# Second-layer attention: the order of two transposes and the next scores on TensorE

**Trace summary.** How to read it: one execution, slowest core, us unless ns; L and a number is a source line. 1 busy time by engine, 2 the same in 40 slices (tenths; PEclk the granted TensorE clock), 3 DMA queues, 4 the chain that set the end, 5 groups by cost and what they waited for, 6 DMA issues and landing times.

```text
span 519.6 us, 9688 instructions; the slowest of 8 cores (514.2 to 519.6 us)
## 1 busy us (share of the span) xinstructions
PE 491.9 (95%) x3308; PEld 421.7 (81%) x3308; DVE 417.6 (80%) x891; ACT 296.5 (57%) x813; POOL 341.4 (66%) x502
## 2 busy tenths in 40 slices
PE   9899899999999999999999999999999988979892
PEld 8688788888888888888888888889988966757671
DVE  2879989889979988978987987869878887766575
ACT  3478567657666766766756656621312876755600
POOL 0769989998999975964943951998577864172100
PEclk9999999999999999999999999999999998989999
DMA  7255131323123230230220220223131321010001
GB/s 154 105 160 173 52 112 62 103 81 107 56 70 117 80 100 25 80 100 3 84 79 2 82 81 1 81 83 103 75 101 49 103 71 53 1 43 2 1 1 40
DMA packets 13009, 37.36 MB, mean 72 GB/s; under 512 B 1824, under 2 KB 2080, under 8 KB 12832
## 3 DMA queue, kind: packets, MB, share of 16 engines
q1 hardware_dynamic: 12960, 36.73, 22.5%
HBM read 36.20 MB, written 0.52 MB: 71 GB/s over the span
## 4 chain that ended last, share of the span: by engine, by line
PE 76%; DVE 10%; ACT 5%; issue 3%; POOL 3%; DMA 2%; SPq 1%; DVEq 0%; POOLq 0%; ACTq 0%
PE bank L572 22%; PE bank L574 21%; PE bank L573 21%; PE bank L943 3%; PE bank L738 2%; DMA stage<-in_w_kv 2%; PE bank L931 1%; ACT probs L1331 1%; PE bank L962 1%; DVE newton L1690 1%; ACT probs L1195 1%; POOL wq_l L439 1%; ACT probs L1205 1%; DVE probs L1764 1%; DVE newton L1695 1%
## 5 line engine op out<-in xcount | busy, mean ns | idle before, releaser
L437 POOL CAST wq_h<-stage 128x256 fp32r<-128x256 f32 x92 | 52.4, 570 | 60.0 <-PE bank L574 49.7
L439 POOL TENSOR_TENSOR wo_l<-stage,wo_h 128x256 fp32r<-128x256 f32 x96 | 83.9, 874 | 7.7
L439 POOL TENSOR_TENSOR wq_l<-stage,wq_h 128x256 fp32r<-128x256 f32 x92 | 76.5, 832 | 7.4
L1149 ACT ACTIVATE work<-bank 64x512 f32<-64x512 f32 (+3 forms) x113 | 63.7, 569 | 26.8 <-PE bank L574 16.1
L572 PE MATMUL bank<-xT_h,wq_h 128*128 128x512 f32 (+1 forms) x200 | 72.2, 361 | 3.9 <-DVE wq_l L1476 1.7
L574 PE MATMUL bank<-xT_h,wq_l 128*128 128x512 f32 (+1 forms) x200 | 70.5, 352 | 0.0
L573 PE MATMUL bank<-xT_l,wq_h 128*128 128x512 f32 (+1 forms) x200 | 70.3, 352 | 0.0
L572 PE MATMUL bank<-wo_h,aT_hl 128*128 128x512 f32 x152 | 60.9, 400 | 2.1 <-DVE aT_hl L1476 1.2
L437 POOL CAST wo_h<-stage 128x256 fp32r<-128x256 f32 x96 | 58.2, 607 | 3.6 <-PE bank L574 3.6
L573 PE MATMUL bank<-wo_l,aT_hl 128*128 128x512 f32 x152 | 59.4, 391 | 0.0
L574 PE MATMUL bank<-wo_h,aT_hl 128*128 128x512 f32 x152 | 59.4, 391 | 0.0
(11 more groups left out here) (167 smaller groups left out, 1437.2 us busy)
## 6 DMA issues: line engine op xcount, KB each, us to landing
stage<-in_w_o SPq DMA_DIRECT2D x16, 512.0 KB, 3.6
stage<-in_w_q SPq DMA_DIRECT2D x14, 512.0 KB, 3.9
stage<-in_w_kv SPq DMA_DIRECT2D x16, 256.0 KB, 2.6
stage<-in_w_down SPq DMA_DIRECT2D x4, 512.0 KB, 3.7
probs<-in_xT SPq DMA_DIRECT2D x4, 256.0 KB, 5.7
stage<-in_w_q SPq DMA_DIRECT2D x4, 256.0 KB, 8.4
xn<-in_x SPq DMA_DIRECT2D x1, 1024.0 KB, 7.3
stage<-in_w_up0a SPq DMA_DIRECT2D x2, 512.0 KB, 4.1
```

Of the source, the lines that this page charges most:

```text
L437: nc.gpsimd.tensor_copy(w_h[key][:, piece], raw).then_inc(s_high, 1)
L439: last = nc.gpsimd.tensor_tensor(w_l[key][:, piece], raw, word(w_h[key][:, piece]), ALU.subtract)
L1149: return nc.scalar.activation(dst, src, ACT.Copy)
```

**Starting point.**

- median of 3 runs: 521.73 us (521.32 to 521.79)
- the profiled execution: time: 521.37 us
- its span, slowest core (core 4): 519.6 us
- spans of the cores: 514.2 to 519.6 us
- TensorE busy: 491.9 us (95%)
- VectorE busy: 417.6 us (80%)
- ScalarE busy: 296.5 us (57%)
- GpSimd busy: 341.4 us (66%)
- scores of the second attention (L931): first at 409.5 us, last at 481.1 us

**Task.**

```python
x = _layernorm(x + L0_attn(x));  x = _layernorm(x + L0_ffn(x))
# second layer, attention
qkv = x @ w_attn + b_attn                      # 512 -> 3 * 512
scores = einsum('bqhd,bkhd->bhqk', q, k) * SCALE + slopes * rel
attn = softmax(where(causal, scores, -inf))
out = einsum('bhqk,bkhd->bqhd', attn, v).reshape(B, S, 512) @ w_proj + b_proj
x = _layernorm(x + out)
x = _layernorm(x + L1_ffn(x))
```

**Modification.** In each of the twelve steps of the loop on TensorE, the scores of the next quad are issued behind the transposes of the first two units of the present quad, and not ahead of them. Nothing is added or removed, and the order on the other engines stays.

```diff
             for n in range(QUADS):
-                if n + 1 < QUADS:
-                    l1_scores(n + 1)
                 if n == 0:
                     pe.wait_ge(s1_v, 3)
                 l1_transposes(4 * n)
                 if n == 0:
                     pe.wait_ge(s1_qraw, 4)
                 l1_transposes(4 * n + 1)
+                if n + 1 < QUADS:
+                    l1_scores(n + 1)
```

**Effect.** Run time went up by 2.7%.

| | before | after |
|---|---|---|
| median | 521.76 us (521.32 to 522.22, 4 runs) | 535.52 us (534.6 to 538.14, 4 runs) |
| ratio | | 1.0272, 95% interval 1.0235 to 1.0309 |
| the profiled execution: time | 521.37 us | 535.29 us |
| its span, slowest core | 519.6 us (core 4) | 533.5 us (core 7) |

The change made the kernel 14.2 us slower by the ratio (2.72% of 521.76 us; the two medians differ by 13.8 us). The forecast of 526.0 us had the direction and less than a third of the size. In some executions the cores of one die show a lower granted clock and the time is longer (583.65 us in one of them, against 523.84 to 526.43 us in the other four of the same kernel); ratios and intervals in this document leave such executions out.

The account below looks back on a forecast made before the run. No engine is full for long; a chain of waits through all four engines bounds the second attention. Delays of 1.5, 1.1 and 1.4 us plus 0.3 us for the other hand-overs sum to +4.3 us: 526.0 us, range 521.6 to 530.0.

Parts of the forecast that it names:

- Scores later by the transposes' own time: Second attention, TensorE: two transposes, 0.82 us for six tiles, precede the scores, so a quad's masks start at least 0.82 us later.
- The waits for the copies: Second attention: with transposes next, TensorE waits for copies emptying the transpose banks, an estimated 0.5 to 0.7 us a quad.
- The three hand-overs on the path: Scores at 439.53, 451.67 and 460.92 us delay the projection, keys' low parts and feed-forward input: about +1.4, +1.5, +1.1 us.
- The 1.5 us: Scores at 451.67 us: masks, a layernorm and the keys' low parts follow, for which TensorE's transposes wait; about +1.5 us.
- The other eight hand-overs: Remaining quads of the second attention: slack or ScalarE's exponentials in the path, transposes also earlier; 0.3 us allowed for all.
- The way to the other side: ScalarE's 11.0 us of waits for transposes shrink, 0.3 us in each of ten quads: about 518.7 us; faster given 0.12.

**Why the prediction had the direction right and the size wrong.**

The second attention's loop takes twelve steps; a step works on a quad, which is four units of a pair of heads each. By the hand-over of a quad is meant the place where its scores follow on TensorE the work for the quad before it; there are eleven.

**The main cause.** Before the change the next quad's scores stood between the last transposes of one quad and the first of the next, and they filled the time in which VectorE or ScalarE empties the transpose banks. Now they stand behind transposes that cannot start until those banks are empty, and in no step of the kernel after did they start ahead of them; the masks, exponentials and later steps start later with them. Shown: with the old order and only the wait for the emptied banks put ahead of the scores, the kernel took 1.17% longer (0.48 to 1.87%, +6.1 us); with all waits of the two transposes there, and no transpose moved, 1.95% (1.68 to 2.22%, +10.2 us) of the 2.72% that the change costs. In the traces of these two kernels the second attention was 7.5 and 9.8 us longer as the mean of the eight cores, with the change 14.0 us. With only the wait for the exponentials ahead of the scores the time did not change (ratio 0.9997).

**Scores later by the transposes' own time: there, but the smaller part.** The prediction put at least 0.82 us of transposes ahead of the scores first and the waits second. With one transpose instead of two ahead of the scores the kernel still lost 12.3 us of 14.2. What is left of the loss without the waits is about 4 us, by subtraction. In the traces of the eight cores 2.6 of the 4.2 us that are left there are TensorE's busy time, which the clock lengthens (below).

**The waits for the copies: about right for a quad.** An estimated 0.5 to 0.7 us a quad. In the trace after, TensorE waits 8.8 us in eleven waits for copies that empty a bank, and 1.4 us in two before. Ten of the eleven, 8.0 us, stand ahead of scores, 0.8 us each.

**The three hand-overs on the path: about right as a sum, and in part by luck.** The prediction named the scores of quads 5, 7 and 8, at 1.4, 1.5 and 1.1 us. The masks of these quads lagged by a further 0.5, 1.1 and 2.5 us in the trace, 4.1 us against 4.0 us. Their shares were off, and lag in a trace is not yet loss at the end: with the new order in the steps that issue the scores of quads 1, 4 and 8 alone, a lag that grew by 6.4 us left 3.8 us in the measured time. The 1.5 us leaned on TensorE's wait for the keys' low parts, read as 7.4 us in four waits. That row counts each wait twice, for the weight load and for the matmul: the matmuls waited 3.4 us in two, of which one, 1.81 us, lies behind these scores; it became 2.61 us.

**The other eight hand-overs at 0.3 us for all: the step that failed.** It took slack and ScalarE's exponentials to hide nearly everything there. But at seven of these eight TensorE now waits for the emptying of a bank ahead of the scores, 6.3 us in seven waits, against 1.8 us at the three that were named; at the eighth, that of quad 1, it waits 1.65 us for the values where it waited 0.79 us. With the new order left out of the steps for quads 1, 4 and 8 (two of these eight and one of the named three), the kernel still lost 11.1 us, and with it in those three steps alone 3.8 us: both parts agree with about 1.3 us for each of eleven. In the trace, the masks of the eight other quads lagged by a further 7.8 us. Why slack did not hide it is read from the program and was not tested by itself: the masks of a quad need its scores, the next scores now need the copies, and VectorE does 21 of the 48 copies, in turn with its masks. Each delay therefore comes round again as the next step's delay. With every step in the new order the lag never fell from one quad to the next; with three steps alone, the old-order steps behind them gave 0.7 and 1.6 us back.

**The way to the other side: a small part of it came.** It was that ScalarE waits less for the transposes, which come earlier, for 0.3 us in each of ten quads. ScalarE does wait less for transposes (20.6 us before, 19.8 us after, of which the larger part fell from 11.0 to 9.0 us), but it now waits 13.8 us for masks where it waited 0.8 us.

**Not in the sum at all: the clock.** TensorE's busy time in the second attention grew by 3.1 us on the slowest cores, and by 4.7 us as the mean of the eight, for the same 827 matmuls; on the slowest cores the granted clock fell from 0.96 to 0.93. Eight tiles of the last quad took 1.97 us behind an idle time of 2.33 us in the steps before them, and 1.09 us before the change, with the clock of 494 to 506.5 us at 0.86 against 1.00 in 481 to 492.5 us before. What this costs can be seen inside the kernel before: four of its cores kept a clock of 1.00 through the second attention and took 80.5 us for it, three had 0.96 and took 82.6 to 82.8 us, 2.2 us more with 2.8 us more busy time. An estimate by that proportion gives the clock some 3.7 of the 14.0 us; no run held the clock and changed the order.

**What to carry to other kernels.**

Work that stands between two uses of the same few banks, on an engine that keeps the order of its instructions as TensorE did here, may be hiding the emptying of those banks; before it is moved, look at what the instruction behind it will then wait for. In a loop that goes round several engines, do not put a small delay down to slack step by step: multiply it by the steps first, and only then ask what gives it back. A lag that grows between two traces in some steps can be more than these steps cost at the end (here 6.4 us of lag and 3.8 us of time); changing those steps alone measures it. And to tell a moved instruction's wait from its own time, move only the wait.

**What the runs showed of the hardware that was not expected.**

Slow work can follow an idle time that is short, at some distance. In the kernel after, TensorE idled 2.33 us, did eight tiles in 1.11 us and the next eight, 1.4 us later, in 1.97 us:

```profile
498.15 1.11 PE L943 MATMUL bank<-ident_t,probs 128*128 128x128 f32 x8 [2.33 <-ACT ring L1331]
...
500.63 1.97 PE L943 MATMUL bank<-ident_t,ring 128*128 128x128 f32 x8
```

The granted clock was 1.00 from 494 to 499 us and 0.50 from 499.1 to 502.4 us. Here the fall comes behind the idle time and not with it, so that instructions which did not wait took longer. The Trainium skill, page "TensorE: Matmul & The Clock Gate", section "What's actually happening", has two levels of the clock, 1.2 and 2.4 GHz; the 0.50 of the trace, and the ratio of the two rows, 1.8, agree with a step from the upper to the lower.

The idle time alone does not decide it. In one and the same execution of the kernel before, core 4 idled 1.81 us ahead of the transposes at 458.78 us, and its next eight tiles took 1.96 us, at a clock of 0.72 from 457 to 463 us. Core 0 idled the same 1.81 us in the same place, and its eight tiles took 1.08 us at a clock of 1.00. What made the difference no run here shows. So two cores of one execution can differ by 2.2 us in the second attention with the same program (80.5 us on core 0, 82.8 us on core 4), and a comparison of two kernels is surer by the mean of their cores.
